# Delta gate of a Perceiver block on one Trainium2 core: spreading by transposes, and logits from held second-layer weights with two heads side by side

## The chip, the cores and the metric

One core of a Trainium2 chip. The metric is the device time of one execution of the whole program in microseconds; lower is better. Before the change three runs took 2180.82, 2191.20 and 2193.31 us, a median of 2191.2 us.

## What is computed

The program is a Perceiver stack of two layers on 128 sequences of 32 tokens with 128 channels (4096 tokens): cross attention, delta attention and a mixture of experts, then cross attention, self attention and another mixture. The change lies in the delta attention of the first layer. Cut to what matters, in its own words:

```
hs = layernorm(x)                                     # 128 channels, 4 heads of 32
q, k, v = silu(causal_conv4(hs @ W))                  # per head; q and k are divided by their norms
delta = delta rule of q, k, v, beta                   # 32 steps of a sequence in one chunk
short, long = fir5(v), fir64(v)
stats = mean, variance, mean of |.|, norm of short, long, delta, v     # 16 per token and head
hidden = gelu([hs, stats] @ w1 + b1)                  # 128 wide, for each head
logits = hidden @ w2 + b2                             # 4 per token and head
p = softmax(logits / temp) * (1 - 2*0.08) + floor
o = p0*short + p1*long + p2*delta + p3*v + sigmoid(res)*short
o = o * rsqrt(mean(o*o) + 1e-5) * rms_w               # mean over the 32 channels of a head
x = x + o @ Wo
```

## The kernel before, in words

Everything is float32. The delta attention has three parts that run one after the other: `delta_project`, `delta_solve` and `delta_gate`. Channels lie on the 128 partitions, 32 for each of the four heads, and tokens along the free axis, in blocks of 512 tokens, of which there are eight (`NB`); a block is four tiles of 128 tokens (`TILES`). Each engine has its own program with its operations in the order written, and the engines meet at semaphores. `need(engine, semaphore, value)` is a wait that is left out where the value isn't positive. The step functions at the end of each engine's block (`step` in the listing) are the order written out by hand; a step works on three blocks at once, and the arguments say which parts it has.

**Spreading.** A number per token and head (a norm, a gate, an inverted root) has tokens on the partitions when it is made. VectorE first copies each number to the 32 channels of its head (`norm_x`, `gate`, `rms_x`: tokens by channels), and TensorE then turns a 128x128 tile of that, as a product with the identity `env.ident`: L926 in the projection (8 products for a block: q and k, four tiles each), L1518 (`spreads`, four gates with four tiles each) and L1533 (`spread_norms`, four tiles) in the gate. The results `pU` and `pW` are multiplied by what they weigh on VectorE: L875 in the projection, L1425 (`weigh`) and L1437 (`scale`) in the gate.

**The projection** has the convolutions on VectorE (L861), the norms (sums of squares L917, root L828 on ScalarE, inverse and copy L866 and L869), the spreading, and the products of q and k per sequence (L938). GpSimd squares q and k (L798). While it runs, SP loads the constants of the gate (`load_gate_constants`), part of them behind a memset on GpSimd (`zeroed`); the solver waits for all of them.

**The gate**, for a block: the sources short, long, delta and v, their squares (GpSimd, L1263) and absolute values (ScalarE, L1303, L1312, L1314, the sizes) are summed per head by TensorE (`sums`, L1492: for each source three products of 32 array columns each, beside one another; two sources are early, two late). ScalarE and VectorE make the statistics of them (L1320 to L1323, L1392). The first layer runs for each head (`layer`, L1500 and L1501, 512 columns), ScalarE's gelu (L1328) writes `hidden`, which holds two heads, and `logits` (L1507) takes a tile of 128 tokens of `hidden` as the held operand and moves the four columns of `w2`: four products a head. The logits stand in `pL` with tokens on partitions. VectorE adds the bias and takes off the largest (`shift`, L1398 to L1401), ScalarE takes exponents (L1332, with a table load), VectorE divides (`share`, L1406 to L1408) and copies to the channels (`widen`, L1416, four operations). After the weighing GpSimd adds the four parts (L1282), ScalarE squares the mix (`square_mix`, L1337), TensorE sums (`mean_squares`, L1526), ScalarE takes the root (`root`, L1342, with a table load), VectorE inverts and copies (`invert`, L1429, L1432), TensorE spreads, VectorE scales (`scale`, L1437), TensorE projects (L1540) and VectorE adds to x (L1442).

In `step(n, ...)` of the gate TensorE's order is: the first two gate spreads of block n, layer 0 of block n+1, two more spreads, layer 1, the projection of block n-1, the delta products of block n+2 (`deltas`, L1479), then logits and layers 2 and 3 of block n+1, the mean squares of n, the sums of n+2, the norm spreads of n. ScalarE's is: early sizes of n+2, gelu 0 and 1 of n+1, the copy of the delta products (`take_delta`, L1308), gelu 2 and 3, the squared mix of n, late sizes of n+2, exponents of n+1, root of n, statistics of n+2. VectorE's is: weigh n, add n-1, the short filter of n+2, shift and share of n+1, invert n, widen n+1, scale n, statistics of n+2. The spread of the second gate waits for the scaling of the block before (`out_ready`), as it overwrites what the scaling reads. `front` is false in the last two steps, `gates` in the last.

Of the kernel before, what the change touches and what calls it, by code (L numbers as in the profile page):

```python
# [705 lines left out]
def delta_project(nc, env, name, m, gate_const):  # L706
# [5 lines left out]
    with ExitStack() as own:  # L712
# [67 lines left out]
        def _(pool):  # L780
            env.semaphores.clear_used(pool)
            pool.memset(gate_const.w1s[:, :, :], 0.0).then_inc(zeroed, 1)
# [120 lines left out]
        def _(pe):  # L903
# [237 lines left out]
def gate_constants(env, sb):  # L1141
    c = Env()
    c.firs = sb("b_firs", [P, GATE_SHORT])
    c.w1 = sb("b_w1", [P, P])
    c.w1s = sb("b_w1s", [P, HEADS, P])
    c.w2 = sb("b_w2", [P, GATE_NE])
    c.b1 = sb("b_b1", [P, 1])
    c.b2 = sb("b_b2", [P, GATE_NE])
    c.temp = sb("b_temp", [P, 4])
    c.res = sb("b_res", [P, HEADS])  # L1150
    c.rmsw = sb("b_rmsw", [P, 1])
    c.wo = sb("b_wo", [P, D])
# [4 lines left out]
    c.LOADS = 8 + GATE_STATS * HEADS + HEADS  # L1157
    return c


def load_gate_constants(sp, env, c, zeroed):
# [3 lines left out]
    sp.dma_start(c.w2[:, :], i["L0_attn_mlp_w2"]).then_inc(c.loaded, 16)  # L1165
# [3 lines left out]
    sp.dma_start(c.b2[:, :], i["L0_attn_mlp_b2"].partition_broadcast(P)).then_inc(c.loaded, 16)  # L1169
# [3 lines left out]
    sp.wait_ge(zeroed, 1)  # L1173
    for h in range(HEADS):
# [10 lines left out]
def delta_gate(nc, env, m, c):  # L1185
# [3 lines left out]
    GATE_STEPS = 4  # L1189
    EARLY, LATE = (1, 3), (2, 0)  # L1190
    with ExitStack() as own:
# [9 lines left out]
        hidden = sb("b_hidden", [P, 2, BLK])  # L1201
# [22 lines left out]
        logit_sum, gate_step, gate_shifted = sem("b_logit_sum"), sem("b_gate_step"), sem("b_gate_shifted")  # L1224
        gate_exp, gate_ready = sem("b_gate_exp"), sem("b_gate_ready")
# [73 lines left out]
        def _(act):  # L1299
# [44 lines left out]
            def step(n, s, before, gates, front):  # L1344
# [10 lines left out]
                square_mix(n)  # L1355
                if front:
# [13 lines left out]
            for h in range(HEADS):  # L1370
                gelu(0, h)
            exponents(0)
# [4 lines left out]
        def _(dve):  # L1377
# [16 lines left out]
            def shift(n):  # L1394

                gs = Steps(dve, gate_step, GATE_STEPS * n)
                dve.wait_ge(logit_sum, HEADS * (n + 1))
                gs.then(nc.vector.tensor_tensor(logit[:, :, :], pL[:, :, :, :].rearrange("p t h e -> p (t h) e"),  # L1398
                                                bcast(c.b2[:, :], 1, TILES * HEADS), ALU.add)).wait()
                gs.then(nc.vector.tensor_reduce(gtop[:, :], logit[:, :, :], X, ALU.max)).wait()  # L1400
                nc.vector.tensor_tensor(logit[:, :, :], logit[:, :, :], bcast(gtop[:, :], 2, NE), ALU.subtract).then_inc(gate_shifted, 1)  # L1401

            def share(n):
                gs = Steps(dve, gate_step, GATE_STEPS * n + 2)
# [66 lines left out]
        def _(pe):  # L1471
            def deltas(n, s):
                pe.wait_ge(staged, n + 1)
                need(pe, delta_ready, n)
                pe.sem_inc(waited, 1)
# [27 lines left out]
            def logits(n, h):  # L1503
                pe.wait_ge(hid_ready, HEADS * n + h + 1)
                need(pe, gate_step, GATE_STEPS * (n - 1) + 1)
                for t in range(TILES):
                    last = nc.tensor.matmul(pL[:, t, h, :], lhsT=hidden[:, h % 2, t * P:(t + 1) * P], rhs=c.w2[:, :], start=True, stop=True)  # L1507
                last.then_inc(logit_sum, 1)


            def spreads(n, s, which):
                for e in which:
# [4 lines left out]
                    for t in range(TILES):  # L1517
                        last = nc.tensor.matmul(pW[:, (e + s) % 2, t * P:(t + 1) * P], lhsT=gate[:, e, t * HEADS:(t + 1) * HEADS, :], rhs=env.ident[:, :],  # L1518
                                                start=True, stop=True)
# [9 lines left out]
            def spread_norms(n, s):  # L1529
                pe.wait_ge(rms_ready, n + 1)  # L1530
                pe.wait_ge(weighed, NE * (n + 1) - 1)
                for t in range(TILES):
                    last = nc.tensor.matmul(pW[:, s, t * P:(t + 1) * P], lhsT=rms_x[:, t * HEADS:(t + 1) * HEADS, :], rhs=env.ident[:, :],  # L1533
                                            start=True, stop=True)
# [8 lines left out]
            def step(n, s, before, gates, front):  # L1543
# [27 lines left out]
            layer(0, 0, 0)  # L1571
            for h in range(1, HEADS):
                layer(0, 0, h)
                logits(0, h - 1)
            logits(0, HEADS - 1)
# [1445 lines left out]
```

## Time and profile before

| | |
|---|---|
| median of three runs | 2191.2 us (2180.82 to 2193.31) |
| the profiled execution | 2178.85 us |
| its span, first to last instruction | 2176.7 us |
| TensorE, VectorE, ScalarE, GpSimd busy | 74%, 63%, 48%, 31% of the span |
| granted TensorE clock, mean | 0.864 of full |
| projection, solver, gate | about 685 to 795, 795 to 915, 915 to 1135 us |

Reading: PE is TensorE's matmuls, PEld its weight loads, DVE is VectorE, ACT ScalarE, POOL GpSimd; L12 is line 12 of the kernel. A matmul's duration holds its tail, so the pace is read from starts. A product in float32 shows as two matmul instructions, so four products count x8. The granted clock is the share of TensorE's 2.4 GHz that the throttle let through; its two levels are 1.00 and 0.50 (1.2 GHz), and a window that holds both shows a mean.

### The profile page before, as it was taken

How to read it: one execution, taken by the hardware profiler on the slowest of the kernel's cores; microseconds unless marked ns; L12 is line 12 of the kernel's file. 1: busy time of each engine (PE TensorE's matmuls, PEld its weight loads, DVE VectorE, ACT ScalarE, POOL GpSimd, SP SyncE). 2: the span in 40 equal slices, each digit the busy share in tenths (PEclk: the TensorE clock that was granted, in tenths of full speed). 3: DMA queues.
4: the chain of work that ended last, by engine and by line, in shares of the span. 5: the costliest groups of instructions: out<-in, count | busy, mean ns of one | idle time of the engine just before them, and what ended most of it. 6: DMA issues, size and time to landing. Idle time of an engine off the chain costs nothing. (4 is left out here: it accounts for less than half of the span.)

```text
span 2176.7 us, 56837 instructions
## 1 busy us (share of the span) xinstructions
PE 1616.4 (74%) x20353; PEld 1289.4 (59%) x20353; DVE 1380.7 (63%) x4308; ACT 1035.2 (48%) x2616; POOL 672.2 (31%) x664
## 2 busy tenths in 40 slices
PE   4888898889886776589975999688751883229890
PEld 3777777777775665456653797455421662129890
DVE  5888898898985777345545354644520996716562
ACT  2667676676774532154433353256520653215450
POOL 4454444545420100134312202301100550163415
PEclk8999999999996886599977999899975995559995
DMA  5112222122201030000003111344326022213222
GB/s 121 42 45 58 61 60 60 43 58 61 61 21 18 2 136 15 3 1 2 0 28 107 42 47 44 81 85 136 100 65 168 2 39 40 86 59 87 80 73 82
DMA packets 158291, 126.17 MB, mean 58 GB/s; under 512 B 19304, under 2 KB 148144, under 8 KB 158128
## 3 DMA queue, kind: packets, MB, share of 16 engines
q1 hardware_dynamic: 151984, 111.49, 19.9%
q0 software_dynamic: 6144, 12.60, 2.0%
q8 instruction: 92, 1.51, 0.3%
q14 instruction: 71, 0.58, 0.1%
HBM read 91.51 MB, written 32.54 MB: 57 GB/s over the span
## 5 line engine op out<-in xcount | busy, mean ns | idle before, releaser
L607 PE MATMUL a_pS<-a_ctxT,a_q_heads 128*128 128x256 f32 x1024 | 258.7, 398 | 62.0 <-DVE a_top L508 51.8
L448 ACT ACTIVATE a_prob<-a_prob,a_bias 128x256 f32<-128x256 f32 x512 | 252.5, 501 | 0.0
L607 PEld LDWEIGHTS a_pS<-a_ctxT,a_q_heads 128*128 128x128 f32 x1024 | 191.2, 197 | 91.9 <-DVE a_top L508 49.5
L533 DVE TENSOR_SCALAR a_prob<-a_prob,a_share 128x256 f32<-128x256 f32 x512 | 243.8, 549 | 2.3
L508 DVE CUSTOM_DVE_ANT_0 a_prob<-a_pS,a_mask_f 128x256 f32<-128x256 f32 x512 | 189.4, 419 | 65.1 <-PE a_pS L607 44.4
L457 ACT ACTIVATE a_probT<-a_pP 128x1024 f32<-128x1024 f32 x128 | 131.0, 1024 | 181.8 <-PE a_pP L617 181.6
L410 POOL TENSOR_SCALAR a_mask_f<-a_mask_i 128x1028 f32<-128x1028 int32 x32 | 119.6, 3736 | 191.3 <-DMA a_mask_i<-in_mask_Bx1xSxS_ik 176.4
L617 PE MATMUL a_pP<-ident,a_prob 128*128 128x128 f32 x1024 | 153.1, 293 | 4.6 <-DVE a_prob L533 4.6
L617 PEld LDWEIGHTS a_pP<-ident,a_prob 128*128 128x128 f32 x1024 | 135.8, 208 | 18.0 <-DVE a_prob L533 9.2
L415 POOL TENSOR_TENSOR a_q_heads<-xlnT,a_hmask 128x512 f32<-128x512 f32 x128 | 135.0, 1082 | 0.0
L2041 POOL DMA_INDIRECT f_rows<-f_slots_out,f_slot x64 | 62.4, 975 | 124.2 <-issue 71.8
L448 ACT ACTIVATION_READ_ACCUMULATOR a_prob<-a_prob,a_bias 128x1 f32 x512 | 99.5, 194 | 0.0
L2839 PE MATMUL d_pS<-d_kx,d_qx 128*32 128x128 f32 x1024 | 36.4, 284 | 73.2 <-POOL d_kx L2706 70.9
L2703 POOL TENSOR_TENSOR d_qx<-d_qs,d_jmask 128x512 f32<-128x512 f32 x32 | 33.4, 1043 | 175.9 <-ACT d_qs L2738 175.9
L628 PE MATMUL a_pO<-a_probT,a_ctx_n 128*32 128x128 f32 x2048 | 83.1, 280 | 5.6 <-ACT a_probT L457 5.6
L1917 ACT ACTIVATE f_own_gate<-f_gate 128x352 f32 x80 | 39.5, 496 | 93.9 <-PEq L1650 71.1
L2032 POOL DMA_INDIRECT f_slots_in<-f_rows,f_slot x64 | 64.5, 1008 | 52.7 <-DVE f_rows L2202 28.5
L2839 PEld LDWEIGHTS d_pS<-d_kx,d_qx 128*32 128x32 f32 x1024 | 27.8, 113 | 79.2 <-issue 79.1
L2041 POOL DMA_INDIRECT e_y<-e_slots_out,e_slot x32 | 30.7, 959 | 135.9 <-SPq L2075 126.5
L1994 PE MATMUL f_pX<-ident,f_rows 128*128 128x128 f32 x80 | 22.9, 286 | 66.9 <-DMA f_rows<-f_slots_in 65.8
L422 POOL TENSOR_TENSOR a_left_w<-a_left_r,a_bgmask 16x512 f32<-16x512 f32 x32 | 33.3, 1040 | 125.7 <-DVE a_attnT L545 125.7
L2780 DVE TENSOR_REDUCE d_top<-d_pS 128x16 f32<-128x512 f32 x32 | 21.8, 681 | 75.5 <-PE d_pS L2839 75.2
(531 smaller groups left out, 4268.2 us busy)
## 6 DMA issues: line engine op xcount, KB each, us to landing
a_mask_i<-in_mask_Bx1xSxS_ik SPq DMA_DIRECT2D x128, 128.5 KB, 3.8
a_ctx_n<-in_ctx SPq DMA_DIRECT2D x32, 512.0 KB, 4.7
c_ctx_n<-in_ctx SPq DMA_DIRECT2D x32, 512.0 KB, 3.9
f_slots_in<-zero SPq DMA_DIRECT2D x20, 256.0 KB, 3.3
f_rows<-f_slots_in SPq DMA_DIRECT2D x80, 64.0 KB, 1.8
f_slots_out<-f_res SPq DMA_DIRECT2D x80, 64.0 KB, 1.6
e_slots_in<-zero SPq DMA_DIRECT2D x10, 256.0 KB, 3.1
e_rows<-e_slots_in SPq DMA_DIRECT2D x40, 64.0 KB, 1.8
```

Source lines behind the costliest of these rows:

```text
L410: nc.gpsimd.tensor_scalar(mask_f[:, s, :, :], mask_i[:, o, :, :], 0.0, MASKED, ALU.is_equal, ALU.mult).then_inc(maskf_ready, 1)
L415: last = nc.gpsimd.tensor_tensor(q_heads[:, s, b, :, :], bcast(qt[:, b, :], 1, H), bcast(hmask[:, :], 2, S), ALU.mult)
L448: last = nc.scalar.activation(prob[:, s, b, g, :], prob[:, s, b, g, :], ACT.Exp, bias=bias[:, s, m:m + 1], scale=SCALE, accum_out=total[:, ...
L457: nc.scalar.activation(probT[:, b % 2, :, :], pP[:, :, :], ACT.Copy).then_inc(probT_ready, 1)
L508: last = nc.vector.tensor_tensor_reduce(prob[:, s, b, g, :], pS[:, h, g % 2, :], mask_f[:, s, b, 0:KC * P], 1.0, LOWEST, ALU.add, ALU.max, ...
L533: last = nc.vector.tensor_scalar(prob[:, s, b, g, :], prob[:, s, b, g, :], share[:, s, m:m + 1], None, ALU.mult)
L607: last = nc.tensor.matmul(pS[:, h, g % 2, :], lhsT=q_heads[:, s, b, g * HL:(g + 1) * HL, :], rhs=ctxT[:, s, b, :], start=True, stop=True)
L617: last = nc.tensor.transpose(pP[:, c, g * P:(g + 1) * P], prob[:, s, b, g, c:LEFT:KC], env.ident[:, :])
L628: last = nc.tensor.matmul(pO[g * S:(g + 1) * S, b, :], lhsT=ctx_n[:, j, b, c, g * S:(g + 1) * S], rhs=probT[:, b % 2, c, g * P:(g + 1) * P ...
L2032: pool.indirect_dma_start(r.slots_in[q][:, :], bass.IndirectOffsetOnAxis(r.slot[:, q, k, t:t + 1], 0), source(k, t), None).then_inc(scatte ...
L2041: pool.indirect_dma_start(y[:, at, k, :], None, r.slots_out[q][:, :], bass.IndirectOffsetOnAxis(r.slot[:, q, k, t:t + 1], 0)).then_inc(fet ...
L2839: last = nc.tensor.matmul(pS[a * POS:(a + 1) * POS, s, m * PR:(m + 1) * PR, :], lhsT=qx[:, s, m, a, :], rhs=kx[:, s, a, :, :], start=True, ...
```

## The change

The three products with the identity become transposes (`nc.tensor.transpose`, same operands, same place, same waits). The logits are made the other way round: `w2` is widened with zeros to 32 columns and held, and the 512 columns of `hidden` move; a head's logits land on 32 partitions of their own (four of them used), so that two heads' products stand side by side in the array (`logits(n, pair)`). They go to the bank of the delta products (`pE` is `pD`), so the first pair also waits for the copy of those. ScalarE copies the logits to SBUF with the bias as a partition operand (`take_logits`), TensorE turns them with four transposes (`turn_logits`) into `pL`, and VectorE's shift starts with the largest. `hidden` holds four heads in place of two. TensorE's order in the second half of a step is new: layer 2, first pair, layer 3, mean squares, second pair, early sums, turn, late sums, norm spreads. ScalarE's copy stands behind the squared mix and ahead of the late sizes. The constants take two more memsets on GpSimd and three more DMAs on SP, those of `w2` and `b2` behind the memsets.

```diff
@@ delta_project, GpSimd @@
+            pool.memset(gate_const.w2[:, :], 0.0)
+            pool.memset(gate_const.b2[:, :], 0.0)
             pool.memset(gate_const.w1s[:, :, :], 0.0).then_inc(zeroed, 1)
@@ delta_project, TensorE, spread(n) @@
-                        last = nc.tensor.matmul(pU[:, a, t * P:(t + 1) * P], lhsT=norm_x[:, a, t * HEADS:(t + 1) * HEADS, :],
-                                                rhs=env.ident[:, :], start=True, stop=True)
+                        last = nc.tensor.transpose(pU[:, a, t * P:(t + 1) * P], norm_x[:, a, t * HEADS:(t + 1) * HEADS, :].rearrange("p h d -> p (h d)"),
+                                                   env.ident[:, :])
@@ gate_constants, load_gate_constants @@
-    c.w2 = sb("b_w2", [P, GATE_NE])
+    c.w2 = sb("b_w2", [P, S])
-    c.b2 = sb("b_b2", [P, GATE_NE])
+    c.b2 = sb("b_b2", [P, 1])
...
     sp.wait_ge(zeroed, 1)
+    sp.dma_start(c.w2[:, 0:GATE_NE], i["L0_attn_mlp_w2"]).then_inc(c.loaded, 16)
+    for h in range(HEADS):
+        sp.dma_start(c.b2[S * h:S * h + GATE_NE, :], i["L0_attn_mlp_b2"].rearrange("(p a) -> p a", a=1)).then_inc(c.loaded, 16)
@@ delta_gate @@
-    GATE_STEPS = 4
+    GATE_STEPS = 3
-        hidden = sb("b_hidden", [P, 2, BLK])
+        hidden = sb("b_hidden", [P, HEADS, BLK])
+        logitT = sb("b_logitT", [P, BLK])
+        pE = pD[:, :, :].rearrange("p b t -> p (b t)")
-        pL = ps("b_pL", [P, TILES, HEADS, NE])
+        pL = ps("b_pL", [P, TILES, P])
+        by_gate = pL[:, :, :].rearrange("p t (h e) -> p t h e", h=HEADS)[:, :, :, 0:NE]
@@ delta_gate, ScalarE @@
             def gelu(n, h):
                 act.wait_ge(hid_sum, HEADS * n + h + 1)
-                need(act, logit_sum, HEADS * n + h - 1)
-                nc.scalar.activation(hidden[:, h % 2, :], pH[:, h % 2, :], ACT.Gelu, bias=c.b1[:, :]).then_inc(hid_ready, 1)
+                need(act, logit_sum, n)
+                nc.scalar.activation(hidden[:, h, :], pH[:, h % 2, :], ACT.Gelu, bias=c.b1[:, :]).then_inc(hid_ready, 1)
+
+            def take_logits(n):
+                act.wait_ge(logit_sum, n + 1)
+                need(act, logit_turned, n)
+                nc.scalar.activation(logitT[:, :], pE, ACT.Identity, bias=c.b2[:, :]).then_inc(logitT_ready, 1)
...
                 square_mix(n)
+                if gates:
+                    take_logits(n + 1)
                 if front:
                     late_sizes(n + 2, s)
@@ delta_gate, VectorE @@
             def shift(n):
...
-                dve.wait_ge(logit_sum, HEADS * (n + 1))
-                gs.then(nc.vector.tensor_tensor(logit[:, :, :], pL[:, :, :, :].rearrange("p t h e -> p (t h) e"),
-                                                bcast(c.b2[:, :], 1, TILES * HEADS), ALU.add)).wait()
-                gs.then(nc.vector.tensor_reduce(gtop[:, :], logit[:, :, :], X, ALU.max)).wait()
-                nc.vector.tensor_tensor(logit[:, :, :], logit[:, :, :], bcast(gtop[:, :], 2, NE), ALU.subtract).then_inc(gate_shifted, 1)
+                dve.wait_ge(logit_turned, n + 1)
+                gs.then(nc.vector.tensor_reduce(gtop[:, :].rearrange("p (t h) -> p t h", t=TILES), by_gate, X, ALU.max)).wait()
+                nc.vector.tensor_tensor(logit[:, :, :].rearrange("p (t h) e -> p t h e", t=TILES), by_gate,
+                                        bcast(gtop[:, :].rearrange("p (t h) -> p t h", t=TILES), 3, NE), ALU.subtract).then_inc(gate_shifted, 1)
@@ delta_gate, TensorE @@
             def deltas(n, s):
                 pe.wait_ge(staged, n + 1)
                 need(pe, delta_ready, n)
+                need(pe, logitT_ready, n - 1)
...
-            def logits(n, h):
-                pe.wait_ge(hid_ready, HEADS * n + h + 1)
-                need(pe, gate_step, GATE_STEPS * (n - 1) + 1)
+            def logits(n, pair):
+                pe.wait_ge(hid_ready, HEADS * n + 2 * pair + 2)
+                if pair == 0:
+                    pe.wait_ge(delta_ready, min(n + 2, NB) if isinstance(n, int) else n + 2)
+                for h in (2 * pair, 2 * pair + 1):
+                    last = nc.tensor.matmul(pE[S * h:S * h + S, :], lhsT=c.w2[:, :], rhs=hidden[:, h, :], start=True, stop=True)
+                if pair == 1:
+                    last.then_inc(logit_sum, 1)
+
+            def turn_logits(n):
+                pe.wait_ge(logitT_ready, n + 1)
+                need(pe, gate_shifted, n)
                 for t in range(TILES):
-                    last = nc.tensor.matmul(pL[:, t, h, :], lhsT=hidden[:, h % 2, t * P:(t + 1) * P], rhs=c.w2[:, :], start=True, stop=True)
-                last.then_inc(logit_sum, 1)
+                    last = nc.tensor.transpose(pL[:, t, :], logitT[:, t * P:(t + 1) * P], env.ident[:, :])
+                last.then_inc(logit_turned, 1)
...
             def step(n, s, before, gates, front):
...
                     deltas(n + 2, s)
                 if gates:
+                    layer(n + 1, 1 - s, 2)
                     logits(n + 1, 0)
-                    layer(n + 1, 1 - s, 2)
+                    layer(n + 1, 1 - s, 3)
+                mean_squares(n)
+                if gates:
                     logits(n + 1, 1)
-                    layer(n + 1, 1 - s, 3)
-                    logits(n + 1, 2)
-                    logits(n + 1, 3)
-                mean_squares(n)
                 if front:
                     sums(n + 2, s, EARLY)
+                if gates:
+                    turn_logits(n + 1)
+                if front:
                     sums(n + 2, s, LATE)
                 spread_norms(n, s)
```

The products of `spreads` and `spread_norms` in the gate are turned into transposes in the same way as that of `spread`.

## Rows read from the trace of the kernel before

**Rows 1.** Window sums, mid projection and gate loop (us and count per engine, PEclk, DMA).
```profile
720.00:780.00 60.00, 52.98 (x1006) 40.91 (x1005) 55.04 (x90) 37.90 (x54) 12.12 (x12) 0.98 0.01 2
972.00:1116.40 144.40, 137.85 (x1388) 91.42 (x1385) 75.59 (x138) 74.41 (x109) 49.96 (x46) 0.94 0.00 1
```

**Rows 2.** Timeline of TensorE, one gate step (start, length with tails, engine, line).
```profile
1020.71 1.16 PE L1533 MATMUL b_pW<-ident,b_rms_x 128*128 128x128 f32 x8
1021.70 2.23 PE L1518 MATMUL b_pW<-ident,b_gate 128*128 128x128 f32 x16
1024.16 1.10 PE L1500 MATMUL b_pH<-xlnT,b_w 128*128 x2 [0.23 <-DVE b_stats L1392]
...
1025.95 1.95 PE L1518 MATMUL b_pW<-ident,b_gate 128*128 128x128 f32 x16
...
1029.45 1.05 PE L1540 MATMUL b_pY<-b_wo,b_normed 128*128 128x128 f32 x8
...
1031.68 1.03 PE L1507 MATMUL b_pL<-b_w,b_hidden 128*128 128x4 f32 x8
...
1038.83 1.12 PE L1526 MATMUL b_pY<-blockones,b_mix 128*128 128x4 f32 x8
1039.88 1.06 PE L1492 MATMUL b_pSt<-b_longT,b_statw 128*32 x1
...
1045.00 1.16 PE L1533 MATMUL b_pW<-ident,b_rms_x 128*128 128x128 f32 x8
```

**Rows 3.** Window sums: the sums, a layer 0, a stretch of transposes (PEclk: granted clock).
```profile
1039.70:1043.10 3.40, 3.40 (x14) 0.93 (x16) 1.11 (x6) 2.92 (x4) 0.00 (x0) 0.51 0.00 0
1073.70:1077.10 3.40, 3.40 (x7) 1.35 (x7) 0.93 (x2) 0.00 (x0) 1.26 (x1) 0.51 0.00 0
1148.90:1152.30 3.40, 2.42 (x17) 1.68 (x16) 1.71 (x7) 3.38 (x8) 0.00 (x0) 1.00 1.11 354
```

**Rows 4.** Timeline of TensorE in the first cross attention: four transposes in a row.
```profile
306.77 0.60 PE L581 MATMUL a_pC<-ident,a_ctx_n 128*128 128x128 f32 x4
```

**Rows 5.** Timeline of all engines, another gate step, from the norm spreads on.
```profile
1067.67 4.18 DVE L1416 SCALAR_TENSOR_TENSOR b_gate<-b_logit,b_floor 128x512 f32<-128x512 f32 x4
...
1067.99 1.27 POOL L1263 TENSOR_TENSOR b_squares<-b_longT 128x512 f32 x1 [5.96 <-PE b_pSt L1492]
...
1069.22 1.48 POOL L1263 TENSOR_TENSOR b_squares<-b_vT 128x512 f32 x1
...
1071.78 0.73 DVE L1437 SCALAR_TENSOR_TENSOR b_normed<-b_mix,b_rmsw,b_pW 128x512 f32<-128x512 f32 x1
...
1072.66 1.13 PE L1518 MATMUL b_pW<-ident,b_gate 128*128 128x128 f32 x8 [2.79 <-DVE b_normed L1437]
```

**Rows 6.** Timeline of all engines, the last step that makes gates.
```profile
1112.86 0.22 DVE L1398 TENSOR_TENSOR b_logit<-b_pL,b_b 128x64 f32<-128x64 f32 x1 [6.36 <-PE b_pL L1507]
...
1113.63 0.35 ACT L1332 ACTIVATE b_logit<-b_logit,b_rtemp 128x64 f32<-128x64 f32 x1
...
1116.23 2.49 DVE L1416 SCALAR_TENSOR_TENSOR b_gate<-b_logit,b_floor 128x512 f32<-128x512 f32 x4
...
1116.37 2.08 PE L1533 MATMUL b_pW<-ident,b_rms_x 128*128 128x128 f32 x8 [2.65 <-DVE b_rms_x L1432]
...
1118.64 0.74 DVE L1437 SCALAR_TENSOR_TENSOR b_normed<-b_mix,b_rmsw,b_pW 128x512 f32<-128x512 f32 x1
```

**Rows 7.** Timeline of ScalarE in the step of rows 2: gelu, squared mix, table load.
```profile
1037.18 0.69 ACT L1328 ACTIVATE b_hidden<-b_pH,b_b 128x512 f32<-128x512 f32 x1 [1.92 <-PE b_pH L1501]
1037.76 0.62 ACT L1337 ACTIVATE b_mix<-b_mix 128x512 f32<-128x512 f32 x1
...
1039.44 1.28 ACT L1332 ACT_TABLE_LOAD   x1
```

**Rows 8.** Timeline of VectorE in the projection: its two waits for the spreads.
```profile
722.05 1.28 DVE L875 TENSOR_TENSOR b_unit<-b_act_qk,b_pU 128x512 f32<-128x512 f32 x2 [3.94 <-PE b_pU L926]
...
789.39 1.28 DVE L875 TENSOR_TENSOR b_unit<-b_act_qk,b_pU 128x512 f32<-128x512 f32 x2 [3.98 <-PE b_pU L926]
```

More of the change, by code:

```diff
@@ L1156, in gate_constants @@
     c.loaded = env.semaphores.keep("b_gate_const_in")
-    c.LOADS = 8 + GATE_STATS * HEADS + HEADS
+    c.LOADS = 7 + GATE_STATS * HEADS + 2 * HEADS
     return c
@@ L1164, in load_gate_constants @@
     sp.dma_start(c.w1[:, :], i["L0_attn_mlp_w1"][0:P, :]).then_inc(c.loaded, 16)
-    sp.dma_start(c.w2[:, :], i["L0_attn_mlp_w2"]).then_inc(c.loaded, 16)
     sp.dma_start(c.b1[:, :], i["L0_attn_mlp_b1"].rearrange("(p a) -> p a", a=1)).then_inc(c.loaded, 16)
@@ L1168, in load_gate_constants @@
     sp.dma_start(c.temp[:, 0:1], i["L0_attn_logit_temp"].partition_broadcast(P)).then_inc(c.loaded, 16)
-    sp.dma_start(c.b2[:, :], i["L0_attn_mlp_b2"].partition_broadcast(P)).then_inc(c.loaded, 16)
     sp.dma_start(c.res[:, :], i["L0_attn_conv_res_logit"].partition_broadcast(P)).then_inc(c.loaded, 16)
@@ L1224, in delta_gate @@
         logit_sum, gate_step, gate_shifted = sem("b_logit_sum"), sem("b_gate_step"), sem("b_gate_shifted")
+        logitT_ready, logit_turned = sem("b_logitT_ready"), sem("b_logit_turned")
         gate_exp, gate_ready = sem("b_gate_exp"), sem("b_gate_ready")
@@ L1371, in _ @@
                 gelu(0, h)
+            take_logits(0)
             exponents(0)
@@ L1396, in shift @@
                 gs = Steps(dve, gate_step, GATE_STEPS * n)
-                dve.wait_ge(logit_sum, HEADS * (n + 1))
-                gs.then(nc.vector.tensor_tensor(logit[:, :, :], pL[:, :, :, :].rearrange("p t h e -> p (t h) e"),
-                                                bcast(c.b2[:, :], 1, TILES * HEADS), ALU.add)).wait()
-                gs.then(nc.vector.tensor_reduce(gtop[:, :], logit[:, :, :], X, ALU.max)).wait()
-                nc.vector.tensor_tensor(logit[:, :, :], logit[:, :, :], bcast(gtop[:, :], 2, NE), ALU.subtract).then_inc(gate_shifted, 1)
+                dve.wait_ge(logit_turned, n + 1)
+                gs.then(nc.vector.tensor_reduce(gtop[:, :].rearrange("p (t h) -> p t h", t=TILES), by_gate, X, ALU.max)).wait()
+                nc.vector.tensor_tensor(logit[:, :, :].rearrange("p (t h) e -> p t h e", t=TILES), by_gate,
+                                        bcast(gtop[:, :].rearrange("p (t h) -> p t h", t=TILES), 3, NE), ALU.subtract).then_inc(gate_shifted, 1)
             def share(n):
-                gs = Steps(dve, gate_step, GATE_STEPS * n + 2)
+                gs = Steps(dve, gate_step, GATE_STEPS * n + 1)
                 dve.wait_ge(gate_exp, n + 1)
@@ L1517, in spreads @@
                     for t in range(TILES):
-                        last = nc.tensor.matmul(pW[:, (e + s) % 2, t * P:(t + 1) * P], lhsT=gate[:, e, t * HEADS:(t + 1) * HEADS, :], rhs=env.ident[:, :],
-                                                start=True, stop=True)
+                        last = nc.tensor.transpose(pW[:, (e + s) % 2, t * P:(t + 1) * P],
+                                                   gate[:, e, t * HEADS:(t + 1) * HEADS, :].rearrange("p h d -> p (h d)"), env.ident[:, :])
                     last.then_inc(spread, 1)
@@ L1532, in spread_norms @@
                 for t in range(TILES):
-                    last = nc.tensor.matmul(pW[:, s, t * P:(t + 1) * P], lhsT=rms_x[:, t * HEADS:(t + 1) * HEADS, :], rhs=env.ident[:, :],
-                                            start=True, stop=True)
+                    last = nc.tensor.transpose(pW[:, s, t * P:(t + 1) * P], rms_x[:, t * HEADS:(t + 1) * HEADS, :].rearrange("p h d -> p (h d)"),
+                                               env.ident[:, :])
                 last.then_inc(rms_spread, 1)
@@ L1570, in _ @@
             deltas(1, 1)
-            layer(0, 0, 0)
-            for h in range(1, HEADS):
+            for h in range(HEADS):
                 layer(0, 0, h)
-                logits(0, h - 1)
-            logits(0, HEADS - 1)
+                if h % 2 == 1:
+                    logits(0, h // 2)
+            turn_logits(0)
             sums(1, 1, EARLY)
```

## The prediction, made before the changed kernel was run

> **What bounds the kernel now.** I read the page first, then the window sums by stage, then the timeline of one step of the gate, engine by engine, then the two places where that step runs otherwise. The change lies in two stages, the projection (about 685 to 795 us) and the gate (915 to 1135 us); together they are 15% of the span, so only what happens in them counts. In the middle of the projection VectorE is busy 55.0 of 60 us and TensorE 53.0; in the loop of the gate TensorE is busy 137.9 of 144.4 us and VectorE only 75.6 [rows 1]. So VectorE binds the projection and TensorE the gate, by their busy shares.
>
> One step of the gate shows it line by line: from one group of norm spreads to the next 24.29 us, and TensorE waits once, 0.23 us [rows 2]. The reader should see where those 24.3 us go: five groups that spread (20 products with the identity), layers of 1.79 us, 3.6 us of logits (1031.68 to 1038.83 less two layers), and sums that take 5.1 us. The sums take so long because the granted clock is 0.51 from 1039.7 to 1043.1 us, its lower level of 1.2 GHz [rows 3]: it fell behind the logits and the mean squares, whose matmuls move four columns each. At the upper level the four groups of sums would take about 3.5 us, 0.87 per group of three side by side (an estimate: 5.12 less half of the slow stretch).
>
> **Where TensorE is not the bound.** Two stretches show what lies under it. In the last step that makes gates there are no sums. The softmax then stands alone: shift at 1112.86, exponents at 1113.63, TensorE waits 2.65 us for the norms, and the scaling of the mix starts at 1118.64, because on VectorE it stands behind the four widenings (2.49 us) and not because the norms are late [rows 6]. And once in the loop, when no fall slowed the sums, TensorE came to its spreads too early: the widenings took 4.18 us in place of 2.49, while GpSimd squared at 1067.99 and 1069.22, the scaling came at 1071.78, TensorE stood 2.79 us [rows 5], and the clock was 0.51 from 1073.7 to 1077.1 [rows 3]. So a quicker TensorE meets a chain through ScalarE and VectorE.
>
> **The change, part by part, per step.** *Spreading.* A transpose is one matmul instruction, a product of this type two: four products take 0.99 us from start to start [rows 2], four transposes 0.60 with their tail [rows 4], so I take 0.45 off each of five groups, 2.25 us. *Logits.* 3.57 us become two pairs of 512-column products at no more than a sums group, 0.87 each, plus four transposes, 0.45, and some 0.4 for four more changes between 128 and 32 array columns (1038.83 to 1039.88 holds the one before the sums; an estimate). TensorE's own work falls by about 3.2 us.
>
> *What is added on the other engines.* ScalarE copies the logits with their bias (0.62 us, as its other 512-wide operations [rows 7]); on its queue the late sizes, the exponents and the root stand behind that. VectorE loses one operation of 0.22. *What is moved.* The mean squares now stand ahead of the second pair of logits, directly behind layer 3. They need the squared mix, which ScalarE makes only behind the fourth gelu [rows 7]. Before, two groups of logits lay in between; now TensorE waits.
>
> *The loop that results*, from the end of one scaling to the next: statistics on VectorE (0.71, an estimate from the scaling's 0.73 [rows 5], as wide) and the handing over to layer 0 (0.23 [rows 2]) 0.94; layer 0, two spreads at half, layer 1, projection and deltas, layer 2, first pair, layer 3: 1.79 + 2.61 + 2.23 + 1.79 + 0.96 + 1.79 = 11.17 [rows 2]; gelu and square (1.20 by their starts [rows 7]) with two hand-overs of 0.23: 1.66; mean squares 1.05 and second pair 0.86: 1.91. Then on ScalarE the copy, two sizes and a table load of 1.28, which comes behind them [rows 7]: 0.20 + 0.53 + 1.13 + 1.28 = 3.14 (the early sums, the turn and the shift take 2.98 beside it). From the exponents to the end of the scaling 5.75 [rows 6]. Sum 24.57 us, against 24.29 now: what TensorE saves turns into three waits, about 1.7 us before the mean squares, 1.9 before the norm spreads, 2.1 before the second gate's spread.
>
> *What the waits bring.* First, the early squares of GpSimd follow the sums at once and now meet the widenings; each square that ran beside them stretched one by about 0.85 us [rows 5]. Between 0 and 1.7, I take 0.85, one of two. Second, the clock: between the late sums and layer 0 lie some 5.7 us in which TensorE runs eight transposes. Behind the wait of 2.79 us the level fell and layer 0 ran in it [rows 3, 5]. Price between 0.5 (half of the fall in the wait) and 1.7 us (3.4 us at half speed); I take 1.2. Third, gelu wait, mean squares and one pair stand where the fall is now, so it falls on the early sums and the turn again: between 0 (its cost lies beside ScalarE's 3.14) and 1.5; I take 1.0. Sum 27.6 us, 3.3 more than now. Six steps make sums; one of them already ran that way, so five count: +16.5 us.
>
> *Outside the loop.* Before it, the gates of block 0 wait for the copy and the turn with nothing beside: +1.6 (copy, turn, two hand-overs). In the last two steps: the chain without sums +1.2, the last spreads -2.2: -1.0. In the projection the spreads are hidden by VectorE except in the first and the last block, where it waits 3.94 and 3.98 us for them [rows 8]; the first runs 16 instructions at the low level, about 3.5 us of that wait (an estimate), of which half goes, 1.7; of the last 1.95 us at the upper level 0.9 goes: -2.6. In between they cost and give nothing while VectorE has its 55 of 60; if the clock falls there for want of matmuls, all of it can be lost, so 0 is the other end. Three small DMAs more on SP's queue and two memsets more on GpSimd before them come in the projection and are waited for only at the start of the solver, some 80 us later; without that cover they would cost a few microseconds.
>
> Sum: 16.5 + 1.6 - 1.0 - 2.6 = **+14.5 us**, on the profiled execution's 2178.85 us 2193.4. That one lies 12.4 us under the median of the runs, 2191.2, so on the median **2206 us**. All lower bounds give +1.9 (25.07 per step), 2193; all upper ones +26.6, 2218.
>
> **Rivals.** *TensorE stays the bound* and the chain is shorter than I add it: its step would be 24.29 less 0.23, the fall's 1.7, 2.25 and 1.0, so 19.1 us; six times 5.2, with 2.6 and 1 outside, are 35 us: 2156 us. For it speaks the busy share [rows 1]; against it the 2.65 us that stand bare already [rows 6]. It decides from the point where the chain behind the second pair, 8.9 us in my sum (3.14 and 5.75), is shorter than the 5.0 us that the sums, the turn and two spreads fill on TensorE. 0.12.
>
> *The waits cost nothing more*: the loop closes at 24.6 us, GpSimd's squares miss the widenings, and the falls lie in the waits: 2188 to 2198 us, about 2191, no change. For it: the sum without them is certain to 0.5 us only. Against: the step that already ran so [rows 5]. 0.20.
>
> *Transposes do not hold the clock.* If a stretch of transposes counted as standing, the second spreads and the turn would bring a third fall in each step, 1.5 us more in six steps: +9, 2215 us, slower. Against it: from 1148.9 to 1152.3 TensorE ran transposes only, and the granted clock was 1.00, 2.4 GHz [rows 3]. I give it 0.05. The Trainium skill has this rule, in "TensorE: Matmul & The Clock Gate", Part 4: PE-mode transpose, where full clock is said not to engage for transposes, since they don't count as a busy engine in the same way; that row disagrees.
>
> *The pairs don't run side by side.* Then each costs 0.87 more, both on the loop: +1.7 in seven blocks, 12 us, 2218. But the sums are twelve 512-column products in 5.12 us and a layer two in 1.79 [rows 2], which only products side by side can do, so 0.03.
>
> **How the numbers follow.** Half a per cent, 11 us, is about what a measurement of this kernel tells from no change. My forecast (2198 to 2218 by itself) has 0.60, of it 0.50 above that mark and 0.10 below; with the two slower rivals 0.58 are slower, with the rival without cost 0.30 the same, 0.12 faster. The range leaves out the faster rival and the tail above the upper bounds: 2183 to 2218.
>
> **What would show it.** Right: steps of about 27 us in the gate; TensorE waiting before the mean squares for ScalarE, before the norm spreads for the inverted roots, and before the second gate's spread for the scaling; low clock at layer 0 and at the early sums; transposes at 0.11 us; the first block's wait of 3.94 us in the projection at about 2.2. Wrong: a gate loop with TensorE gapless and steps under 23 us, or a granted clock near 1.00 throughout with steps of 24.6.

## The result, and the profile after

The changed kernel takes 2199.4 us (median of eight runs, 2196.53 to 2204.92), the kernel before, on the same chip, 2185.3 us (eight runs, 2173.06 to 2193.31): ratio 1.0066, 95% interval 1.0045 to 1.0088, 14.1 us slower. The forecast was +14.5 us and 2206 us, on a median of 2191.2. The profiled execution of after took 2204.92 us, the longest of its eight, and that of before is a short one; between these two the distance is 26.1 us, and what that means is taken up behind the experiments.

From block 0's scaling to block 5's, five steps of the gate, the window sums of before and after (us, busy time and count of TensorE's matmuls and weight loads, VectorE, ScalarE and GpSimd, then the granted clock; the last two columns, share and rate of DMA, play no part here). The second block is after's, and its first line is the middle of the projection, to be read beside [rows 1]:

```profile
973.30:1097.30 124.00, 120.21 (x1282) 78.22 (x1281) 67.81 (x121) 64.32 (x96) 45.14 (x43) 0.93 0.00 1
```

```profile
720.00:780.00 60.00, 48.20 (x956) 35.23 (x956) 52.49 (x86) 38.26 (x54) 10.81 (x11) 0.95 0.01 2
983.20:1119.50 136.30, 109.17 (x1080) 54.14 (x1080) 67.55 (x116) 66.94 (x99) 43.01 (x41) 0.88 0.00 1
1029.30:1034.70 5.40, 4.20 (x28) 1.06 (x21) 1.40 (x6) 5.21 (x8) 0.98 (x1) 1.00 0.00 0
1037.10:1044.00 6.90, 5.01 (x13) 2.59 (x12) 3.95 (x7) 2.39 (x4) 1.26 (x1) 0.51 0.01 2
```

TensorE works 11 us less in the loop and the loop takes 12.3 us more: 27.3 us a step, not 24.8. The last two lines answer to [rows 3]: the early sums and the turn run at 1.00 now, and a stretch at 0.51, 6.9 us long, lies further on. One step of after on TensorE, beside [rows 2] (start, length with tail, line; in brackets the wait and its releaser):

```profile
1023.06 1.05 PE L1523 MATMUL b_pD<-b_hidden,b_w 128*32 128x512 f32 x4
1024.04 1.13 PE L1515 MATMUL b_pH<-xlnT,b_w 128*128 x2
...
1027.32 1.06 PE L1549 MATMUL b_pY<-blockones,b_mix 128*128 128x4 f32 x8 [1.29 <-ACT b_mix L1349]
...
1035.18 0.66 PE L1556 MATMUL b_pW<-ident,b_rms_x 128*128 128x128 f32 x4 [1.68 <-DVE b_rms_x L1446]
1036.62 0.66 PE L1541 MATMUL b_pW<-ident,b_gate 128*128 128x128 f32 x4 [0.79 <-DVE b_gate L1430]
1039.18 1.09 PE L1541 MATMUL b_pW<-ident,b_gate 128*128 128x128 f32 x4 [1.89 <-DVE b_normed L1451]
1040.06 1.96 PE L1515 MATMUL b_pH<-xlnT,b_w 128*128 x2
1041.81 1.91 PE L1516 MATMUL b_pH<-b_stats,b_w1s 128*128 128x512 f32 x2
1043.52 0.72 PE L1541 MATMUL b_pW<-ident,b_gate 128*128 128x128 f32 x3
```

The waits stand where the prediction put them: for the squared mix, for the norms, for the scaling (and a fourth, 0.79, for the first widening). Layer 0 takes 3.46 us from start to start (1040.06 to 1043.52) and took 1.79; the spread ahead of it 0.88. The other engines in the same step, beside [rows 5] and [rows 7]:

```profile
1031.15 1.28 ACT L1344 ACT_TABLE_LOAD   x1
1031.69 0.23 DVE L1413 TENSOR_REDUCE b_gtop<-b_pL 128x16 f32<-128x64 f32 x1 [6.75 <-PE b_pL L1531]
...
1032.44 0.35 ACT L1344 ACTIVATE b_logit<-b_logit,b_rtemp 128x64 f32<-128x64 f32 x1
...
1034.72 1.30 POOL L1270 TENSOR_TENSOR b_squares<-b_vT 128x512 f32 x1
1035.04 3.33 DVE L1430 SCALAR_TENSOR_TENSOR b_gate<-b_logit,b_floor 128x512 f32<-128x512 f32 x4
...
1038.30 0.73 DVE L1451 SCALAR_TENSOR_TENSOR b_normed<-b_mix,b_rmsw,b_pW 128x512 f32<-128x512 f32 x1
```

One of GpSimd's squares runs beside the widenings, which take 3.33 us and not 2.49, and the scaling stands behind them.

### The profile page after: what moved, and what is told of

It reads as the page before. It is cut to its first block and busy times, and to the rows that moved or that the text cites. A ratio compares the mean times of both kernels' runs of the same rounds, so it can differ in the third digit from the quotient of the medians.

```text
span 2203.2 us, 56067 instructions
## 1 busy us (share of the span) xinstructions
PE 1597.2 (72%) x19969; PEld 1239.6 (56%) x19969; DVE 1380.5 (63%) x4300; ACT 1040.3 (47%) x2624; POOL 669.9 (30%) x666
## 5 line engine op out<-in xcount | busy, mean ns | idle before, releaser
L2066 POOL DMA_INDIRECT e_y<-e_slots_out,e_slot x32 | 30.7, 959 | 136.3 <-issue 136.3
```

What stands on the lines that cost most here:

```text
L2066: pool.indirect_dma_start(y[:, at, k, :], None, r.slots_out[q][:, :], bass.IndirectOffsetOnAxis(r.slot[:, q, k, t:t + 1], 0)).then_inc(fet ...
```

## The experiments

Each is timed in five rounds against the kernel before on its own chip. "Step" is the mean of the five steps above, "clock" the granted clock in them, "gate" the time from the first delta products to the last scaling's end, all of the profiled execution.

| kernel | step | clock | gate | ratio to before, 95% |
|---|---|---|---|---|
| before | 24.8 | 0.93 | 215.2 | 1 |
| after | 27.3 | 0.88 | 237.7 | 1.0066 (1.0045 to 1.0088) |
| 1 gate's transposes alone | 23.9 | 0.91 | 212.8 | 0.9973 (0.9952 to 0.9994) |
| 2 logits alone | 27.6 | 0.93 | 238.5 | 1.0115 (1.0086 to 1.0144) |
| 3 projection's transposes alone | 26.0 | 0.92 | 227.0 | 1.0005 (0.9986 to 1.0025) |
| 4 after, waits filled | 26.5 | 0.95 | 230.2 | 1.0065 (1.0043 to 1.0087) |
| 5 after, scaling early | 27.3 | 0.88 | 238.9 | 1.0105 (1.0072 to 1.0138) |
| 6 after, second pair first | 26.7 | 0.88 | 227.8 | 1.0083 (1.0053 to 1.0113) |
| 7 after, sizes first | 27.2 | 0.88 | 237.1 | 1.0084 (1.0054 to 1.0114) |
| 8 after, squares late | 27.2 | 0.87 | 234.7 | 1.0085 (1.0053 to 1.0117) |
| 9 after, scaling and statistics early | 26.4 | 0.88 | 228.8 | 1.0052 (1.0034 to 1.0070) |
| 10 after, all orders | 22.4 | 1.00 | 202.3 | 0.9957 (0.9942 to 0.9973) |
| 11 as 1, VectorE, ScalarE, GpSimd as 10 | 24.1 | 0.93 | 210.9 | 0.9964 (0.9943 to 0.9984) |
| 12 as 10, VectorE's order back | 23.3 | 0.94 | 212.3 | 0.9986 (0.9965 to 1.0006) |

**1 and 2: which part costs?** Run 1 is the kernel before with the change's lines of `spreads` and `spread_norms`; run 2 is after with the old lines of these two and of `spread` in the projection.

```diff
@@ 1, on before, spreads (spread_norms likewise); 2, on after, is the reverse @@
-                        last = nc.tensor.matmul(pW[:, (e + s) % 2, t * P:(t + 1) * P], lhsT=gate[:, e, t * HEADS:(t + 1) * HEADS, :], rhs=env.ident[:, :],
-                                                start=True, stop=True)
+                        last = nc.tensor.transpose(pW[:, (e + s) % 2, t * P:(t + 1) * P],
+                                                   gate[:, e, t * HEADS:(t + 1) * HEADS, :].rearrange("p h d -> p (h d)"), env.ident[:, :])
```

> The kernel before with the gate's spreads and norm spreads as transposes, everything else as before (logits and projection too). Theory, a chain lies just under TensorE: five groups save 2.25 us of TensorE per step, but the chain from one scaling to the next (through ScalarE's table load and VectorE's widenings) stops it at 23 to 24 us a step, TensorE waits before the norm spreads or the second gate's spread, and a low-clock stretch appears at layer 0: steps of 23 to 24.5 us against 24.3, ratio 0.996 to 1.001. Rival, TensorE stays the bound: steps of 22.0 us without waits, ratio 0.994.

> The changed kernel with all spreads (gate and projection) as products with the identity again: only the new logits, their turn and the moved mean squares are left of the change. Theory, the loss comes from the logits' part (ScalarE's copy and what is queued behind it, the mean squares behind layer 3): steps of 27.5 to 28.5 us against 27.4 in the changed kernel and 24.3 before, ratio 1.006 to 1.011. Rival, the loss comes from the transposes (waits that let the clock fall at layer 0): steps of 25 us, layer 0 at the upper level with 1.8 us, ratio 1.000 to 1.003.

The first theory held in both, though run 2's ratio lies just past its range, which ended at 1.011. The transposes alone gain a little, and TensorE is not the bound behind them. In an ordinary step of run 1 it waits twice, for the scaling and for the statistics:

```profile
1047.21 0.63 PE L1518 MATMUL b_pW<-ident,b_gate 128*128 128x128 f32 x4 [0.49 <-DVE b_normed L1437]
1049.10 1.12 PE L1500 MATMUL b_pH<-xlnT,b_w 128*128 x2 [1.26 <-DVE b_stats L1392]
```

Of its six falls of the clock two lie at layer 0, each behind a wait of 3.6 us for the scaling, as the theory has it; the other four stayed at the sums, which I had not expected. The loss is the logits' part. In run 2 the mean clock of the loop is that of before, 0.93, but TensorE stands 20.6 of 137.9 us, where in before it stands 3.8 of 124.0: the waits cost time by themselves there, and not only through the clock.

**3: the projection.** Before with the change's line of `spread`, nothing else.

```diff
-                        last = nc.tensor.matmul(pU[:, a, t * P:(t + 1) * P], lhsT=norm_x[:, a, t * HEADS:(t + 1) * HEADS, :],
-                                                rhs=env.ident[:, :], start=True, stop=True)
+                        last = nc.tensor.transpose(pU[:, a, t * P:(t + 1) * P], norm_x[:, a, t * HEADS:(t + 1) * HEADS, :].rearrange("p h d -> p (h d)"),
+                                                   env.ident[:, :])
```

> The kernel before with the projection's spread alone as transposes. My prediction: the projection's stage is 2.6 us shorter (1.7 in its first block, 0.9 in its last). Rival, the low clock that follows takes it back: the first wait of VectorE falls from 3.94 to about 2.1 us, but the stretch of low clock behind it lasts longer, and the stage changes by less than 0.7 us. The whole time is within 0.3 per cent of before either way.

The first wait fell to 2.12 us, the last to 3.23. The stage took 107.9 us, 1.1 less than in before, but it takes 108.1 to 110.6 in the four profiles with products (before, 1, 2, 11) and 107.9 to 110.3 in the ten with transposes: no gain can be told. This run showed something else. Its gate is the unchanged one, and it took 227.0 us, where before took 215.2:

```profile
979.30:1109.20 129.90, 120.26 (x1275) 79.39 (x1276) 71.26 (x122) 61.52 (x91) 44.36 (x41) 0.92 0.00 1
```

TensorE is as busy as in before (120.26 and 120.21 us), but five steps take 5.9 us more: four of its six falls lie at layer 0, as the one in [rows 3, 5] did, and not on the sums. The same code has loops of both kinds.

**4: filling the waits.**

```diff
+            def fill(n, count):
+                pe.wait_ge(gate_shifted, n + 1)
+                for i in range(count):
+                    nc.tensor.matmul(pL[:, :, :].rearrange("p t q -> p (t q)"), lhsT=c.w1[:, :], rhs=logitT[:, :], start=True, stop=True)
...
                     if e == 1:
+                        fill(n, 1)
                         need(pe, out_ready, n)
...
+                    fill(n + 1, 1)
                 spread_norms(n, s)
+                    fill(n + 1, 1)
```

> The changed kernel with three more 512-column products per step on TensorE, into a bank that nobody reads then: ahead of the norm spreads, behind them, and ahead of the second gate's spread, where TensorE waits 1.7, 0.8 and 1.9 us. They compute nothing that is used. Theory, the clock falls at layer 0 for want of matmuls in these waits: the granted clock is 1.00 there, layer 0 takes 1.8 us in place of 3.46 and the second spread 0.45 in place of 0.88, steps of 25.5 to 26 us against 27.4, ratio to the kernel before 0.999 to 1.003. Rival, the clock falls whatever TensorE does there: layer 0 stays at 3.4 us, and the products lengthen the steps to 27.4 to 28.5, ratio 1.006 to 1.010.

Each theory holds by half: layer 0 by the first, the ratio by the rival. Window sums of the second pair with the early sums, and of the filled stretch with layer 0 at its end:

```profile
1046.90:1050.30 3.40, 3.40 (x16) 0.61 (x8) 0.00 (x0) 2.48 (x4) 0.00 (x0) 0.50 0.00 0
1055.00:1063.00 8.00, 7.08 (x30) 3.73 (x30) 6.56 (x10) 4.39 (x7) 1.98 (x3) 1.00 0.00 0
```

Layer 0 ran at full clock (1.81 us): with the waits ahead of it filled, the level held there, so it is in them that it falls. But the level then fell behind the wait for the squared mix, on the second pair and the early sums, which the exponents wait for, and three of the five steps still took 27.0 to 27.1.

**5 to 8: one order at a time**, each aimed at one wait of the chain.

```diff
@@ 5, VectorE @@
-                    widen(n + 1)
+                    widen(n + 1, (0,))
                 scale(n, s)
+                    widen(n + 1, (1, 2, 3))
@@ 6, TensorE @@
-                mean_squares(n)
                     logits(n + 1, 1)
+                mean_squares(n)
@@ 7, ScalarE @@
                 square_mix(n)
+                    late_sizes(n + 2, s)
                     take_logits(n + 1)
-                    late_sizes(n + 2, s)
@@ 8, GpSimd, early_squares @@
                 need(pool, stat_sum, n)
+                need(pool, out_ready, n - 2)
```

> The changed kernel with the scaling of the mix right behind the first widening on VectorE, the other three widenings behind it. Theory, the scaling queued behind the widenings holds the second gate's spread and layer 0 (1.9 us of TensorE's wait per step): that wait falls under 0.5 us, steps of 25 to 25.6 us against 27.4, ratio to the kernel before 0.998 to 1.002; if the fall of the clock at layer 0 comes of this wait, layer 0 runs at the upper level as well and the step is 23.5 to 24. Rival, what is late next closes the loop: the second widening, now behind the scaling, or the statistics; steps of 27 us or more, ratio 1.005 or above.

> The changed kernel with the mean squares behind the second pair of logits, no longer ahead of it. Theory, the wait for the squared mix holds the second pair, and with it ScalarE's copy and the whole softmax: the copy starts 1.2 to 1.4 us earlier after layer 3, steps of 26.0 to 26.4 us against 27.4, ratio 1.001 to 1.004. Rival, the pair waits for the fourth gelu in any case and the roots come later by the pair's 0.9 us, so that the loop closes through the norm spreads: steps of 27.2 us or more, ratio 1.005 to 1.009.

> The changed kernel with ScalarE's two late sizes ahead of its copy of the logits, where it now idles 2.1 us for the second pair, and no longer between the copy and the exponents. Theory, ScalarE's queue (copy, two sizes, table load: 3.1 us) sets when the exponents start: they start 0.9 to 1.1 us earlier, steps of 26.3 to 26.6 us, ratio 1.002 to 1.005. Rival, the early sums and the turn set it (the turn ends 2.2 us behind the copy, the shift 0.5 later): the exponents come at the same distance behind the second pair, steps of 27.2 to 27.5, ratio 1.005 to 1.009.

> The changed kernel with GpSimd's two early squares held until the scaling of the mix is done, so that they no longer run beside the widenings. Theory, a square beside them stretches the widenings by 0.85 us, and these hold the scaling: the four widenings take 2.5 us against 3.33, steps of 26.4 to 26.7, ratio 1.002 to 1.005. Rival, the squares then stretch VectorE's weighing or the short filter instead, or come too late for the early sums: steps of 27.2 us or more, ratio 1.005 to 1.009.

The theories fell: none is faster than after by its ratio, and only run 6 has shorter steps, 26.7 us, which lie between its two ranges. In run 5 my edit left the statistics behind three widenings, and layer 0 waited for them instead (0.98 us): it starts 4.8 us behind the norm spreads, and in after 4.9. In runs 6 and 7 the exponents waited for the other way to them, early sums, turn and shift: 0.90 us in run 6, and in run 7

```profile
1051.77 0.69 ACT L1340 ACTIVATE b_logitT<-b_pD,b_b 128x512 f32<-128x512 f32 x1 [1.10 <-PE b_pD L1523]
1052.48 1.28 ACT L1344 ACT_TABLE_LOAD   x1
1054.58 0.35 ACT L1344 ACTIVATE b_logit<-b_logit,b_rtemp 128x64 f32<-128x64 f32 x1 [0.82 <-DVE b_logit L1414]
```

In run 8 the widenings took 2.49 us, as aimed at, but the clock now fell on the early sums too (1028.7 to 1032.1 us), and the turn started 3.8 us behind the second half of the pair, not 2.2:

```profile
1028.11 0.60 PE L1524 MATMUL b_pD<-b_hidden,b_w 128*32 128x512 f32 x2
...
1031.92 0.72 PE L1532 MATMUL b_pL<-ident,b_logitT 128*128 128x128 f32 x4
```

**9 to 12: orders together.** Run 9 mends run 5. Run 10 has all of it; run 11 puts the three engines' orders on run 1; run 12 is run 10 with VectorE as in after.

```diff
@@ 9 and 10, VectorE (9: invert, then both early widenings around scale) @@
+                    widen(n + 1, (0,))
                 invert(n)
-                    widen(n + 1)
+                    widen(n + 1, (1,))
                 scale(n, s)
                     statistics(n + 2, s)
+                    widen(n + 1, (2, 3))
@@ 10, TensorE @@
-                mean_squares(n)
                     logits(n + 1, 1)
-                    sums(n + 2, s, EARLY)
+                mean_squares(n)
                     turn_logits(n + 1)
+                    sums(n + 2, s, EARLY)
@@ 10, ScalarE @@
                     take_delta(n + 2, s)
+                    delta_size(n + 2, s)
...
                 square_mix(n)
+                    short_size(n + 2, s)
                     take_logits(n + 1)
-                    late_sizes(n + 2, s)
@@ 10, GpSimd: as 8 @@
```

> The changed kernel; on VectorE the scaling stands behind the first widening and the statistics behind the second, the last two widenings behind them, so that neither the second gate's spread nor layer 0 waits for the other widenings. Theory, the chain sets the step: layer 0 starts 3.2 to 3.6 us behind the norm spreads, not 4.9, steps of 25.5 to 26 us against 27.4, ratio 1.000 to 1.004. Rival, the clock sets it: the falls lie 27.3 us apart in four kernels whose chains differ by 1 to 2 us, so what the chain saves comes back as slow matmuls at another place of the step, steps of 27.0 to 27.5, ratio 1.005 to 1.010.

> The changed kernel with all four orders changed at once: second pair, mean squares, turn, then the early sums on TensorE; the size of the delta behind its eviction and the other late size ahead of the logits' copy on ScalarE; first widening, roots, second widening, scaling, statistics, last two widenings on VectorE; early squares on GpSimd behind the scaling. Theory, the chain sets the step: it loses some 0.9 (ScalarE), 1.2 (pair), 1.5 (scaling and statistics) and 0.85 us (squares), steps of 22.5 to 23.5 us, ratio 0.990 to 0.996, faster than both kernels. Rival, the clock's falls take back what each part gives: steps of 25 us or more, ratio 1.002 or above.

> The kernel before with the gate's spreads as transposes (as in the run of the transposes alone) and the same orders on VectorE, ScalarE and GpSimd as in the last kernel; logits as before. Theory: the waits of 0.5 and 1.3 us that TensorE has at the second gate's spread and at layer 0 go, TensorE is the bound, steps of 21.8 to 22.5 us against 23.5 with the transposes alone, ratio 0.990 to 0.995. Rival, the clock takes it back: steps of 23.4 us or more, ratio 0.996 to 1.000.

> The kernel with all four orders changed, with VectorE's order alone put back: the scaling and the statistics behind the four widenings. In the loop of the kernel with all four, the clock never fell and the steps took 22.4 us; layer 0 starts 3.48 us behind the norm spreads there. Theory, each order gives its own part of the chain, with the clock up: layer 0 starts 4.2 us behind the norm spreads (unstretched widenings, scaling and statistics in a row), steps of 23.0 to 23.6 us, ratio 0.996 to 0.999. Rival, the clock decides: with the wait of about 1.9 us before the second gate's spread back, the fall at layer 0 or at the early sums returns in each step, and the steps are 25 to 27.4 us, ratio 1.002 to 1.009: the four orders then give more together than one by one.

Run 9 lies between its theories: layer 0 starts 3.6 us behind the norm spreads, as aimed at, but three of five steps still took 26.6 to 27.1: in each of these the clock fell twice, at layer 0 and on the early sums, and the turn came 3.6 us behind the second half of the pair, not 2.2. Run 10 is faster than both kernels, as its theory had it, with steps of 22.4 us, just under its range. Its five steps, and TensorE from the norm spreads of one on:

```profile
974.10:1086.10 112.00, 97.92 (x1082) 47.58 (x1081) 67.02 (x115) 68.36 (x101) 44.01 (x43) 1.00 0.00 1
```

```profile
1040.58 0.66 PE L1570 MATMUL b_pW<-ident,b_rms_x 128*128 128x128 f32 x4
1041.07 0.60 PE L1555 MATMUL b_pW<-ident,b_gate 128*128 128x128 f32 x4
1042.17 0.63 PE L1555 MATMUL b_pW<-ident,b_gate 128*128 128x128 f32 x4 [0.50 <-DVE b_normed L1459]
1044.06 1.12 PE L1529 MATMUL b_pH<-xlnT,b_w 128*128 x2 [1.26 <-DVE b_stats L1415]
```

The clock is 1.00 throughout: no fall in the loop at all. In run 11 it falls once in each step, on the early sums behind the four-column products, as in before, and the steps are 24.1: there the rival held. In run 12 it falls once in each of four steps, behind the wait for the scaling:

```profile
1021.57 0.63 PE L1549 MATMUL b_pW<-ident,b_gate 128*128 128x128 f32 x4 [1.88 <-DVE b_normed L1459]
1022.37 2.05 PE L1523 MATMUL b_pH<-xlnT,b_w 128*128 x2 [0.17 <-DVE b_stats L1415]
1024.21 1.79 PE L1524 MATMUL b_pH<-b_stats,b_w1s 128*128 128x512 f32 x2
1025.83 1.04 PE L1549 MATMUL b_pW<-ident,b_gate 128*128 128x128 f32 x8
```

```profile
1022.30:1025.70 3.40, 3.33 (x4) 1.41 (x5) 1.16 (x2) 1.28 (x1) 2.64 (x3) 0.50 0.02 5
```

Neither theory of run 12 was whole: the fall came back, as the rival said, but four of the steps take 23.6 to 23.8 us and not 25, near the theory's range. Against run 10's 22.4 that is 1.3 us. Layer 0 starts 3.77 us behind the norm spreads, not 3.48: 0.3 by the chain. From its start to the next spread it takes 3.46 us at the lower level, where run 10 takes 2.27 with a wait of 0.30 in it (1044.06 to 1046.33): 1.2 by the clock. (The rest of the step is 0.2 shorter in run 12.) VectorE's order gives little by itself and most of it by what the clock then does.

## Why the prediction was right, and where it was not

The sign and the mechanism held: TensorE's saved work turned into waits, and on them the clock. The size of the whole held as well, but in part by luck, as terms missed in both directions. Step by step:

- **The chain of 24.57 us and its three waits**: they came as 1.29, 1.68 and 1.89 us, with 0.79 for the first widening, where 1.7, 1.9 and 2.1 were forecast.
- **GpSimd's squares beside the widenings**, 0.85 us: 0.84 measured (3.33 less 2.49), and run 8 shows the cause: moved away, the widenings take 2.49. The Trainium skill, "GPSIMD Engine Reference", 1. Specifications, says that GpSimd and VectorE contend for SBUF where VectorE's operation has two inputs there; the runs agree: in run 8 the squares run beside the weighing, whose other input is in PSUM, and that keeps its 0.69 us.
- **The fall at layer 0**, 1.2 us: mis-sized. It cost 1.67 (3.46 us, not 1.79), since the low stretch was 6.9 us long and I had counted 3.4. The spread ahead of layer 0 ran at the lower level too, 0.88 us, but that cost next to nothing, because layer 0 waits for the statistics as well, which VectorE makes until 1039.74 us: it starts 1.03 us behind the scaling's end, and 0.94 was forecast.
- **The fall on the early sums and the turn**, 1.0 us: failed, the clock was 1.00 there. These two errors cancel in part: 24.57, 0.84 and 1.67 are 27.1, the forecast was 27.6, four steps took 27.4 to 27.6. The other 0.3 lies in small terms of the chain; the two spreads ahead of layer 1, for one, take 1.10 us from start to start and were counted as 0.89.
- **The base.** I took 24.29 us as the ordinary step of before and "five count" as the number of steps that lose. Run 3 shows the same gate with steps of 25.5 to 26.7. The five steps of the loop, 136.3 us in after, lose 12.3 against before's execution (124.0) and 6.4 against run 3's (129.9). The sixth step that makes sums, from block 0's first spread to its scaling, 29.1 us in after, loses 3.3 (25.8) and 0.4 (28.6). So +16.5 stands against 15.6 or 6.8: near the one, far too much for the other. The whole gate is 22.5 or 10.7 us longer. The measured 14.1 us lies between, which fits a median over executions of both kinds; in what shares they come was not measured.
- **Outside the loop**: the prologue up to block 0's first spread, +1.6 us, measured +1.6 (against run 3) or +4.6 (against before); the last two steps, -1.0, measured +2.2; the projection, -2.6, measured about 0, though its first wait fell to 2.12 us, as forecast. In after there are stretches of low clock in the first layers (934.7 to 938.1 and 941.6 to 945.0 us), at the last layer 0 (1119.1 to 1126.0) and behind the projection's first wait, which these terms leave out; what each cost was not separated. The misses here and in the loop offset each other: that 14.5 and 14.1 lie so close is luck.
- **The rivals**: TensorE as the bound is refuted by after, where it stands 27.1 of 136.3 us, and for the transposes alone by run 1, whose steps of 23.9 us are not 22.0. That the waits cost nothing more is refuted by the two items above, the stretched widenings and layer 0. The first pair takes 0.98 us from start to start, so pairs do run side by side. That transposes do not hold the clock is refuted by run 10, with 24 of them in each step at 1.00, and by before itself. Ahead of the stretch of transposes in [rows 3], TensorE had stood 10.29 us and then ran transposes alone; the level rose from 0.50 to 1.00 on them, at 1148.9 us:

```profile
1144.80:1148.80 4.00, 3.66 (x16) 2.96 (x16) 3.93 (x17) 2.71 (x7) 0.00 (x0) 0.50 1.02 360
```

  The Trainium skill, "TensorE: Matmul & The Clock Gate", Part 4: PE-mode transpose, says that full clock does not engage for them; these rows disagree.

Left open: what decides at which wait the clock falls. In runs 10 and 12 TensorE waits about as long per step (2.8 us: 0.50, 1.26, 0.30 and 0.78; and 1.88, 0.17 and 0.78), and only the one with the wait of 1.88 falls. And run 10's gate is 12.9 us shorter than before's, its span only 3.5: from the gate's end on it takes 1053.3 us and before 1044.3, in stages that no edit touches. In the fourteen profiles these stages take from 1041.2 (run 5) to 1054.4 us (run 11), so 9 us is within what executions differ by there; what makes them differ was not followed up.

## What to carry to other kernels

When an engine that sets the pace is made quicker, add up the chain beneath it through all engines, and reorder each of them around the new waits in the same change: here four orders, of which runs 5 to 9 gave no measured gain with one engine's order at a time, gave 24 us together (ratios 1.0066 and 0.9957). Run 10 also takes three of them further than they were tried, and what that alone gives was not separated. Where matmuls are the work, a wait can cost twice, once for itself and once for the matmuls behind it at half the clock, as at layer 0; run 10 shows that it need not. And look at two profiles of the kernel before, as one execution can stand on the good side of its own median.

## What the hardware showed that was not expected

- Run 10's loop never left the granted clock of 1.00, 2.4 GHz, though TensorE stands 14.1 of its 112.0 us; in before it stands 3.8 of 124.0 and the clock fell five times in the five steps.
- In runs 8 and 9 the chain became shorter, as aimed at: the widenings took 2.49 us and not 3.33, and layer 0 started 3.6 us behind the norm spreads and not 4.9. Yet run 8's steps stayed at 27.2 us and three of run 9's at 26.6 to 27.1, as the clock fell a second time in the step, on the early sums, and the matmuls there gave the gain back: the turn came 3.8 and 3.6 us behind the second half of the pair, not 2.2.
